# First tile's last keys copied in front of the second tile's by GpSimd, with a new order of all engines

## The chip, the cores and the metric

The kernel runs on the 8 cores of one Trainium2 chip. Each core computes one batch element with the same program; no core talks to another. The time is the device time of the slowest core, in microseconds (us).

## The reference

The input is `x` of shape (8, 256, 128). An attention layer comes first, then six post-norm layers that share nothing but the running `x`:

```
attn:   q, k, v = x W + b for 16 heads of 64; scores = q k^T / 8
        softmax over the QUERY axis (axis=2); out = concat(attn v) @ l_w.T + l_b
        then x = layernorm(x + out)
layer:  qkv = x @ Wqkv[l];  q = l2norm(q) * q_scale, k = l2norm(k) * k_scale
        q, k rotated by cos/sin tables (with a position scale)
        windows of 32 queries; each sees its own 32 keys and the 32 before them,
        masked to keys j with i-32 <= j <= i; softmax; times v; @ Wo
        x1 = x + that;  xn = layernorm(x1)*g + b
        hg = xn @ W1 + b1;  a, gate = split(hg);  x = x1 + (a * gelu(gate)) @ W2 + b2
final:  layernorm(x + x after the first attention)
```

All data are float32; only the additive mask goes through the matrix engine as bfloat16.

## The kernel before

The 256 tokens of a core are two tiles of 128 tokens. The text calls them **tile a** (t = 0) and **tile b** (t = 1). Windows do not end at the tile border: the first window of tile b needs the last 32 keys and values of tile a. So the key buffer of tile b, `kT[1]`, has 32 columns in front of its 128, and they hold the last 32 keys of tile a. `kT` is laid out per pair of heads: head 0 of a pair on partitions 0 to 63 in one slot, head 1 on partitions 64 to 127 in the other, and the rest is zero, so that one matmul gives the scores of both heads.

The 16 heads are done in two halves of 8. In each layer the steps of a tile are, with the lines of the kernel before:

- `project_qk` j = 0..3 (L742): q of half 0, k of half 0, q of half 1, k of half 1, each into a PSUM bank; `project_v` 0, 1 (L751).
- ScalarE `square` j (L980); VectorE `sum_squares` j (L1210) and `rotate` j (L1202, L1204); GpSimd `add` j (L569), `guard` h (L575), three `norm_step` h (L583, L586, L589), `scale_qk` j (L595); ScalarE `guess_norm` h (L1016 to L1020) between guard and norm steps. Half h of the norm needs j = 2h and 2h+1.
- TensorE `turn_qk` j (L757, four transposes), ScalarE `store_qk` j (L989 for q, L996 and L997 for k).
- TensorE `mask` h (L770) and `score` h (L781); VectorE `maxima` h (L1214) and `shift` h (L1220); ScalarE `exp` h (L1003); `turn_p` h, `store_turned` P h (L1009); TensorE `weigh` h (L801); VectorE `sum_weights`, `recip_sums`, `norm_context` h (L1226, L1231, L1238); `turn_c` h, `store_turned` C h; `project_out` h (L819).
- `residual` (L1244), `deviations` (L720), `square_dev` (L959 to L963), `dev_step` (L1159 to L1166), `normal` (L1173), `turn_xn` (L724), `gain` (L1249), `up` (L828: gates, then factors), `gelu` (L1027), `hidden` (L1256), `down` (L837), `next_x` (L1262).

The attention ahead of the layers has its own functions, ending in 1, with a list of calls per engine.

Nothing is scheduled at run time. Every engine runs its instructions in one fixed order. For the six layers the order of each engine comes from tables of "beats": a step of layer l, tile t, stands at beat `table[stage][t][index] + 8000*l + 2292*t`, and an engine issues its steps in the order of their beats. There is one table for the first layer, one for the four middle layers and one for the last. So layer l+1 of tile a starts while layer l of tile b is unfinished. A step waits for its inputs on semaphores. SyncE issues all loads and the transfers of V into the window layout (`lay_out_v` L525, L527, `cross_v` L514), in its own order, again by beats.

ScalarE reads functions from tables; `use_table` (L888) loads another table only where the function before came from another one. A layer of the middle has four loads: to the gelu table and back, once per tile.

Where the last keys of tile a are written in the kernel before, they come from PSUM, by ScalarE, in the midst of `store_qk` of tile a:

```
for a in range(2):
    rows = slice(64 * a, 64 * a + 64)
    if t == 0:
        nc.scalar.copy(kT[1][rows, chunks, a, 0:WINDOW], source[rows, :, PARTS - WINDOW:PARTS])   # L996
    last = nc.scalar.copy(kT[t][rows, chunks, a, front[t]:front[t] + PARTS], source[rows])        # L997
```

Of the kernel before, what the change touches and what calls it, by code (L numbers as in the profile page):

```python
# [21 lines left out]
PARTS = 128  # L22
# [6 lines left out]
HALF_PAIRS = PAIRS // 2  # L29
LAYERS = 6  # L30
WINDOW = 32
# [43 lines left out]
PROJECT_V = (  # L75
    ((-133, -80), (-2372, -1631)),
    ((901, 1414), (709, 1417)),
    ((1210, 2032), (-185, 35)))
TURN_QK = (
# [3 lines left out]
MASK = (  # L83
    ((-79, 579), (-962, 2254)),
    ((2583, 2952), (1505, 4032)),
    ((2100, 3505), (1411, 1618)))
SCORE = (
    ((125, 1330), (-156, 3099)),
    ((3334, 3734), (2984, 4041)),
    ((2276, 3639), (1619, 2710)))  # L90
SHIFT = (
    ((-1448, -223), (2594, 3551)),
    ((2739, 5357), (4225, 5503)),
    ((3973, 6369), (4151, 4215)))
TURN_P = (
    ((597, 1935), (2035, 3336)),
    ((3744, 3828), (4024, 4344)),
    ((2714, 4033), (2712, 4091)))
PV = (
    ((1333, 2133), (3256, 5614)),  # L100
    ((3825, 4015), (4141, 5411)),
    ((2912, 4578), (3962, 7154)))
TURN_C = (
    ((2128, 2137), (3667, 6119)),
    ((4010, 5949), (4457, 6153)),
    ((4459, 6399), (4224, 7168)))
WO_AT = (
    ((2192, 2497), (6227, 6238)),
    ((6170, 6304), (6224, 6234)),
    ((5777, 9454), (7169, 7170)))  # L110
CENTRE = (
    (4482, 6293),
    (6430, 6478),
    (9464, 7177))
TURN_XN = (
    (5581, 6918),
    (6463, 6974),
    (9479, 7700))
UP = (
    ((5661, 5684), (7840, 7852)),  # L120
    ((6663, 6676), (7631, 7635)),
    ((9993, 10009), (7738, 9737)))
DOWN = (
    (6013, 8227),
    (6821, 7730),
    (12709, 11342))
SQUARE = (
# [3 lines left out]
STORE_V = (  # L131
    ((924, 2730), (612, 2447)),
    ((956, 2689), (946, 1565)),
    ((1682, 2139), (482, 500)))
STORE_QK = (
# [1222 lines left out]
```

## Time and profile before

| | us |
|---|---|
| median of 3 runs | 292.55 (292.15 to 292.8) |
| profiled execution, its own time | 291.0 |
| its span on the slowest core | 289.2 |
| spans of the 8 cores | 288.2 to 289.2 |
| TensorE busy | 270.5 |
| VectorE busy | 221.8 |
| ScalarE busy | 218.0 |
| GpSimd busy | 148.0 |

The span is the time from the first to the last instruction of a core; the time of the execution is 1.8 us more. Busy time of TensorE is modelled from pipelined matmuls, so a busy TensorE may still have small gaps between groups. "Released by" names what ended an engine's idle time.

### The profile page before, as it was taken

The page shows a single profiled execution, that of the slowest core. Times are in us where ns is not written, and L with a number is a line of the kernel's source. Part 1 is how long each engine was busy: PE and PEld are TensorE (multiplying, and loading weights), DVE is VectorE, ACT ScalarE, POOL GpSimd, SP SyncE. Part 2 cuts the span into 40 slices and gives each one's busy share as a digit, 9 for nine tenths or more (in the row PEclk, how much of TensorE's full clock was granted, in tenths as well). Part 3 has the DMA queues.
Part 4 walks back from the last instruction along what each step waited for, and adds up shares of the span by engine and source line. Part 5 has one row for each costly group of instructions (what it writes and reads, how often), then busy time and mean ns, then how long its engine had stood idle before and what let it go on. Part 6 is the DMA issues. An engine that isn't in the chain of part 4 may idle for free.

```text
span 289.2 us, 7531 instructions; the slowest of 8 cores (288.2 to 289.2 us)
## 1 busy us (share of the span) xinstructions
PE 270.5 (94%) x2796; PEld 188.7 (65%) x2796; DVE 221.8 (77%) x491; ACT 218.0 (75%) x528; POOL 148.0 (51%) x209
## 2 busy tenths in 40 slices
PE   8999998989899998999998999989999899989983
PEld 6665573458755586855686566966558775557982
DVE  1377747987778996799967889877999679977566
ACT  3598846786769977689967799766997759896473
POOL 9500094996037990169930579602799108894000
PEclk9999999999999999999999999999999999999998
DMA  6999500417101748005863028670059100294000
GB/s 165 280 303 294 180 2 0 117 30 169 55 0 43 195 122 223 18 2 129 209 184 107 0 52 216 172 186 1 2 141 222 35 2 0 73 221 116 2 0 18
DMA packets 17894, 31.00 MB, mean 107 GB/s; under 512 B 2881, under 2 KB 4673, under 8 KB 17858
## 3 DMA queue, kind: packets, MB, share of 16 engines
q1 hardware_dynamic: 17712, 30.48, 39.9%
q8 instruction: 22, 0.36, 0.6%
q14 instruction: 14, 0.11, 0.2%
q10 hardware_dynamic: 146, 0.04, 0.1%
HBM read 19.37 MB, written 0.13 MB: 67 GB/s over the span
## 4 chain that ended last, share of the span: by engine, by line
PE 60%; ACT 12%; DVE 12%; POOL 6%; issue 5%; SPq 2%; DMA 1%; DVEq 0%; ACTq 0%; POOLq 0%
PE psT L757 9%; PE psA L742 5%; PE psC L819 4%; PE psB L801 4%; POOL arena L569 4%; PE psB L781 4%; PE psC L757 4%; PE psA L781 3%; PE psC L658 3%; PE psC L751 3%; PE psB L742 2%; PE psA L801 2%; ACT arena L980 2%; PE psA L828 2%; ACT L888 2%
## 5 line engine op out<-in xcount | busy, mean ns | idle before, releaser
L569 POOL TENSOR_TENSOR arena<-arena 128x512 f32<-128x512 f32 x48 | 61.1, 1274 | 74.3 <-DVE arena L1204 74.2
L595 POOL TENSOR_TENSOR arena<-arena,rn 128x512 f32<-128x512 f32 x48 | 49.9, 1043 | 2.4
L757 PE MATMUL psT<-ident,arena 128*128 128x128 f32 x288 | 42.2, 276 | 2.0 <-POOL arena L595 2.0
L757 PEld LDWEIGHTS psT<-ident,arena 128*128 128x128 f32 x288 | 32.3, 141 | 15.7 <-POOL arena L595 6.3
L888 ACT ACT_TABLE_LOAD x25 | 32.1, 1283 | 3.0 <-DVE arena L1063 2.6
L1210 DVE TENSOR_REDUCE n<-arena 128x8 f32<-128x512 f32 x48 | 31.6, 677 | 0.6 <-ACT arena L980 0.5
L997 ACT COPY kT<-psT 64x512 f32<-64x512 f32 x48 | 27.9, 582 | 1.9 <-PE psT L757 1.7
L742 PE MATMUL psA<-wqkv,XS 128*128 128x512 f32 x48 | 25.6, 618 | 1.2 <-DVE XS L1262 0.6
L742 PE MATMUL psB<-wqkv,XS 128*128 128x512 f32 x48 | 25.1, 608 | 0.6 <-DVE arena L1204 0.6
L819 PEld LDWEIGHTS psC<-arena,rest 128*128 128x128 f32 x192 | 23.2, 192 | 2.6 <-issue 2.6
L751 PE MATMUL psC<-wqkv,XS 128*128 128x512 f32 x48 | 24.5, 593 | 0.0
L819 PE MATMUL psC<-arena,rest 128*128 128x128 f32 x192 | 24.4, 276 | 0.0
L1202 DVE TENSOR_TENSOR arena<-psA,tables 128x512 f32<-128x512 f32 x24 | 16.5, 686 | 9.0 <-ACT arena L980 7.5
L1226 DVE TENSOR_REDUCE sums<-arena 128x8 f32<-128x512 f32 x24 | 16.3, 679 | 5.1 <-ACT arena L1003 5.0
L565 POOL TENSOR_TENSOR tables<-rotary,scales 128x512 f32<-128x512 f32 x6 | 7.4, 1269 | 24.9 <-DVE Vs L1093 24.9
L980 ACT ACTIVATE arena<-psA 128x512 f32<-128x512 f32 x24 | 14.2, 596 | 7.2 <-PE psA L742 7.2
L989 ACT COPY arena<-psT 128x512 f32<-128x512 f32 x24 | 14.0, 585 | 5.7 <-PE psT L757 5.6
L1009 ACT COPY arena<-psC 128x512 f32<-128x512 f32 x24 | 14.0, 585 | 5.2 <-PE psC L757 4.6
L1003 ACT ACTIVATE arena<-arena 128x512 f32<-128x512 f32 x24 | 15.3, 636 | 3.1 <-DVE arena L1220 2.9
L1202 DVE TENSOR_TENSOR arena<-psB,tables 128x512 f32<-128x512 f32 x24 | 16.5, 686 | 0.3
L980 ACT ACTIVATE arena<-psB 128x512 f32<-128x512 f32 x24 | 14.4, 600 | 3.0 <-PE psB L742 2.8
L1009 ACT COPY arena<-psT 128x512 f32<-128x512 f32 x24 | 14.0, 589 | 3.2 <-PE psT L757 3.0
(131 smaller groups left out, 611.5 us busy)
## 6 DMA issues: line engine op xcount, KB each, us to landing
wqkv<-wqkv_dram SPq DMA_DIRECT2D x36, 256.0 KB, 5.4
Vw<-arena SPq DMA_DIRECT2D x72, 128.0 KB, 2.4
rest<-rest_dram SPq DMA_DIRECT2D x12, 256.0 KB, 5.1
rest<-rest_dram SPq DMA_DIRECT2D x6, 341.0 KB, 7.4
Vw<-arena SPq DMA_DIRECT2D x24, 64.0 KB, 2.0
rest<-rest_dram SPq DMA_DIRECT2D x6, 192.0 KB, 4.0
scales<-scales_dram SPq DMA_DIRECT2D x1, 768.0 KB, 12.6
arena<-vw_dram SPq DMA_DIRECT2D x2, 256.0 KB, 6.9
```

The lines of the kernel that those rows point to most:

```text
L569: nc.gpsimd.tensor_tensor(qs[t][j], qs[t][j], qc[t][j % 2], ALU.add).then_inc(added[t], 1)
L595: nc.gpsimd.tensor_tensor(heads(qs[t][j]), heads(qs[t][j]), rn[t][:, HALF_HEADS * j:HALF_HEADS * j + HALF_HEADS].unsqueeze(2) .to_broadcas ...
L742: nc.tensor.matmul(psAB[t][j % 2][:, :], XS[:, l, tokens(t)], wqkv[:, l % 2, at:at + HALF], start=True, stop=True).then_inc(proj_done[t], 1)
L751: nc.tensor.matmul(psC[t][:, :], XS[:, l, tokens(t)], wqkv[:, l % 2, at:at + HALF], start=True, stop=True).then_inc(projv_done[t], 1)
L757: mm = nc.tensor.transpose(bank[:, 128 * c:128 * c + 128], source[:, 128 * c:128 * c + 128], ident[:, :])
L819: mm = nc.tensor.matmul(psC[t][:, 0:128], rest[:, l % 2, WO + DIM * c:WO + DIM * c + DIM], cT[t][:, c, :], start=c == 0, stop=c == PAIRS - 1)
L888: nc.scalar.preload_act_table_set(name)
L980: nc.scalar.activation(squares[t][j % 2], psAB[t][j % 2][:, :], ACT.Square).then_inc(squared[t], 1)
L997: last = nc.scalar.copy(kT[t][rows, chunks, a, front[t]:front[t] + PARTS], source[rows])
L1009: nc.scalar.copy(dst, bank[:, :].rearrange("p (c t) -> p c t", t=PARTS)).then_inc(stored, 1)
L1202: nc.vector.tensor_tensor(heads(qc[t][j % 2]), heads(bank[:, :]), cos.unsqueeze(1).to_broadcast([PARTS, HALF_HEADS, HEAD]), ALU.mult).then ...
L1210: nc.vector.tensor_reduce(n2[t][:, HALF_HEADS * j:HALF_HEADS * j + HALF_HEADS], heads(squares[t][j % 2]), AX.X, ALU.add).then_inc(summed[t ...
```

## The change

1. `store_qk` of tile a no longer writes into `kT[1]`. It makes two ScalarE copies instead of four for each half of the heads, and no longer waits for the scores of the layer before.
2. A new GpSimd step `copy_front(l, h)` copies the last 32 columns of `kT[0]` to the first 32 of `kT[1]`, both in SBUF, for one half of the heads: 128 partitions, 4 pairs x 2 slots x 32 columns = 256 numbers each. It waits until tile a's keys of this half are stored, and until tile b's scores of the layer before are done.
3. `score` of tile b waits for that step instead of tile a's store.
4. Every beat table has new numbers, and so have the lists of calls of the first attention.

```diff
+            def copy_front(l, h):
+
+                _, _, stored, n = turn_at(l, 0, f"k{h}")
+                pool.wait_ge(stored, n + 1)
+                need(pool, scored[1], 2 * l)
+                chunks = slice(HALF_PAIRS * h, HALF_PAIRS * h + HALF_PAIRS)
+                nc.gpsimd.tensor_copy(kT[1][:, chunks, :, 0:WINDOW], kT[0][:, chunks, :, PARTS - WINDOW:PARTS]).then_inc(front_stored, 1)
+
...
+                if t == 0 and s in FRONT[c]:
+                    copy_front(l, FRONT[c].index(s))
...
-                for k in reversed(range(t + 1)):
-                    _, _, stored, n = turn_at(l, k, f"k{h}")
-                    pe.wait_ge(stored, n + 1)
+                _, _, stored, n = turn_at(l, t, f"k{h}")
+                pe.wait_ge(stored, n + 1)
+                if t == 1:
+                    pe.wait_ge(front_stored, 2 * l + h + 1)
...
-                if t == 0:
-                    need(act, scored[1], 2 * l)
                 for a in range(2):
                     rows = slice(64 * a, 64 * a + 64)
-                    if t == 0:
-                        nc.scalar.copy(kT[1][rows, chunks, a, 0:WINDOW], source[rows, :, PARTS - WINDOW:PARTS])
                     last = nc.scalar.copy(kT[t][rows, chunks, a, front[t]:front[t] + PARTS], source[rows])
...
+FRONT = (
+    (8165, 11136),
+    (6052, 10684),
+    (15416, 15674))
```

The new tables and lists, written out as orders. A letter is the tile, a number the index of the step; a minus sign marks the layer before. A middle layer, from the last steps of the old layer on:

```
TensorE before: qk0a turnC1b- qk1a WO0b- WO1b- qk2a centreb- v0a qk3a turnXNb- v1a upb- downb- turnqk0a mask0a | qk0b qk1b turnqk1a mask1a v0b qk2b turnqk2a
                score0a turnqk3a qk3b v1b score1a turnP0a turnqk0b mask0b weigh0a turnP1a turnqk1b turnC0a weigh1a score0b turnqk2b turnC1a
                WO0a turnqk3b WO1a turnP0b mask1b score1b centrea | weigh0b turnXNa turnP1b upa turnC0b downa weigh1b
TensorE after:  qk0a turnC1b- qk1a WO0b- WO1b- qk2a centreb- v0a qk3a turnXNb- turnqk0a upb- downb- mask0a v1a | qk0b turnqk1a qk1b v0b qk2b turnqk2a
                score0a turnqk3a qk3b mask1a score1a turnP0a v1b turnqk0b weigh0a turnP1a turnqk1b mask0b turnC0a weigh1a score0b turnqk2b mask1b turnC1a
                WO0a turnqk3b WO1a turnP0b score1b centrea | weigh0b turnXNa turnP1b upa turnC0b downa weigh1b
ScalarE before: square1a guess0a sqdevb- square2a storeV0a GELU square3a gelub- EXP storeV1a guess1a storeQK0a square0b square1b storeQK1a storeV0b
                square2b storeQK2a guess0b storeQK3a square3b exp0a storeV1b storeP0a storeQK0b exp1a guess1b storeP1a storeQK1b ...
                exp0b storeQK3b storeP0b sqdeva exp1b GELU gelua storeP1b EXP storeC0b
ScalarE after:  square1a EXP guess0a sqdevb- square2a GELU storeV0a square3a gelub- EXP guess1a storeQK0a square0b storeV1a storeQK1a square1b
                square2b storeQK2a guess0b storeQK3a exp0a storeV0b square3b storeP0a storeV1b exp1a storeQK0b guess1b storeP1a storeQK1b ...
                exp0b storeQK3b storeP0b sqdeva exp1b GELU gelua storeP1b storeC0b
VectorE before: ... sumsq2b max0a shift0a rotate2b sumsq3b max1a shift1a sumw0a recip0a normC0a ...
VectorE after:  ... sumsq2b max0a shift0a rotate2b max1a shift1a sumsq3b sumw0a recip0a normC0a ...
GpSimd before:  ... scale0a add1a add2a guard1a scale1a norm1a add3a scale2a scale3a guard0b add0b norm0b add1b scale0b add2b guard1b scale1b norm1b
                scale2b add3b scale3b
GpSimd after:   ... scale0a add1a scale1a add2a guard1a norm1a add3a scale2a scale3a guard0b add0b norm0b add1b scale0b scale1b FRONT0a guard1b add2b norm1b
                scale2b add3b scale3b FRONT1a
SyncE before:   ... cross_v lay_out_v(a), loads, lay_out_v(b), loads
SyncE after:    ... loads, lay_out_v(a), loads, cross_v lay_out_v(b), loads
```

GELU and EXP are table loads; norm0b and norm1a stand for three steps each, the last of which may change places with an add. In the last layer GpSimd runs FRONT0a between the first and the second norm step of tile b's half 0, and FRONT1a at its very end; TensorE has `turn_p` 0 of tile b and `weigh` 1 of tile a both ahead of `score` 1 of tile b (before: `turn_p` 0 behind it), all loads of `rest` stand ahead of the V transfers of that layer, and its `up` is gates a, gates b, factors a, factors b (before: gates a, factors a, gates b, factors b). In the first layer `normal` of tile a and `up` of tile a come earlier by one step each (ahead of `shift` 1 of tile b on VectorE, of `turn_p` 1 of tile b on TensorE). In the first attention the value projection and the key and query projections of single heads change places by one or two.

## Rows read from the trace of the kernel before

**Rows 1.** The page: busy time, share of the span and instructions of each engine.

```profile
PE 270.5 (94%) x2796; PEld 188.7 (65%) x2796; DVE 221.8 (77%) x491; ACT 218.0 (75%) x528; POOL 148.0 (51%) x209
```

**Rows 2.** Windows: length; PE, PEld, DVE, ACT, POOL busy; granted clock; DMA.

```profile
119.90:158.80 38.90, 37.33 (x424) 26.22 (x424) 32.57 (x68) 31.31 (x70) 21.75 (x32) 1.00 0.44 117
...
236.60:262.00 25.40, 24.19 (x202) 14.55 (x205) 21.04 (x41) 21.92 (x51) 20.41 (x31) 1.00 0.39 90
```

**Rows 3.** Chain of waits, a middle layer. Start us, us, what.

```profile
130.85 1.12 PE psA L742 x2
131.97 0.86 PE psB L742 x2
132.83 0.44 PE psT L757 x4
...
150.72 0.43 PE psC L720 x2
...
157.89 1.07 PE psA L742 x2
```

**Rows 4.** Timeline of ScalarE, middle layer. Start us, us, engine, line, operation, [idle before].

```profile
123.61 0.22 ACT L1016 ACTIVATE log_n<-n 128x16 f32<-128x16 f32 x1 [1.62 <-POOL n L575]
...
133.36 0.25 ACT L996 COPY kT<-psT 64x128 f32<-64x128 f32 x1
...
134.88 0.59 ACT L973 COPY arena<-psC 128x512 f32<-128x512 f32 x1
...
143.50 1.17 ACT L997 COPY kT<-psT 64x512 f32<-64x512 f32 x2
144.70 0.59 ACT L1009 COPY arena<-psT 128x512 f32<-128x512 f32 x1
```

**Rows 5.** Timeline of VectorE, middle layer.

```profile
130.08 0.71 DVE L1262 SCALAR_TENSOR_TENSOR XS<-psT,cols,XR 64x128 f32<-64x128 f32 x2
...
133.85 1.27 DVE L1210 TENSOR_REDUCE n<-arena 128x8 f32<-128x512 f32 x2
...
142.45 0.69 DVE L1238 TENSOR_TENSOR arena<-psA,rinv 128x512 f32<-128x512 f32 x1 [0.17 <-PE psA L801]
```

**Rows 6.** Timeline of TensorE, middle layer.

```profile
129.88 0.60 PE L757 MATMUL psT<-ident,arena 128*128 128x128 f32 x4
...
138.88 1.08 PE L781 MATMUL psB<-kT,arena 128*32 128x128 f32 x32
...
147.56 0.60 PE L757 MATMUL psT<-ident,arena 128*128 128x128 f32 x4
```

**Rows 7.** Timeline of GpSimd, middle layer.

```profile
146.32 1.04 POOL L595 TENSOR_TENSOR arena<-arena,rn 128x512 f32<-128x512 f32 x1
```

**Rows 8.** One line's instructions on GpSimd: duration ns min/median/max.

```profile
L586 POOL TENSOR_SCALAR guess<-guess x24: 257/258/263, 49.2 to 258.2; 128x16 f32<-128x16 f32 x24
...
L558 POOL MEMSET kT<- x2: 1804/2020/2236, 0.8 to 2.6; 128x2048 f32 x1, 128x2560 f32 x1
...
L595 POOL TENSOR_TENSOR arena<-arena,rn x48: 1040/1042/1052, 51.0 to 262.3; 128x512 f32<-128x512 f32 x48
```

**Rows 9.** Timelines of the last layer: table load, scale, score, gates.

```profile
238.70 1.28 ACT L888 ACT_TABLE_LOAD   x1
240.31 0.22 ACT L1016 ACTIVATE log_n<-n 128x16 f32<-128x16 f32 x1 [0.33 <-POOL n L575]
...
262.33 1.04 POOL L595 TENSOR_TENSOR arena<-arena,rn 128x512 f32<-128x512 f32 x1
...
265.48 1.08 PE L781 MATMUL psB<-kT,arena 128*32 128x128 f32 x32
...
280.66 0.88 ACT L1027 ACTIVATE gate<-psA,cols 128x128 f32<-128x128 f32 x3 [0.45 <-PE psA L828]
```

**Rows 10.** Chain of waits, the last layer's V transfer.

```profile
253.84 3.91 DMA Vw<-arena
```

**Rows 11.** Timeline of ScalarE, first layer.

```profile
77.20 0.88 ACT L1027 ACTIVATE gate<-psA,cols 128x128 f32<-128x128 f32 x3
```

More of the change, by code:

```diff
@@ L99 @@
+    ((3833, 4017), (3895, 4144)),
+    ((2577, 3434), (1942, 6350)))
 PV = (
[L100 to L102 removed]
+    ((2000, 3251), (2760, 4624)),
+    ((3889, 4640), (4101, 5163)),
+    ((3393, 4767), (4775, 6517)))
 TURN_C = (
[L104 to L106 removed]
+    ((3246, 3277), (3103, 5536)),
+    ((4591, 5015), (4732, 5545)),
+    ((3413, 8113), (6358, 7038)))
@@ L107 @@
 WO_AT = (
-    ((2192, 2497), (6227, 6238)),
-    ((6170, 6304), (6224, 6234)),
-    ((5777, 9454), (7169, 7170)))
+    ((3700, 3721), (5851, 5873)),
+    ((5047, 6150), (5694, 5931)),
+    ((8049, 9330), (7039, 7040)))
 CENTRE = (
-    (4482, 6293),
-    (6430, 6478),
-    (9464, 7177))
+    (4168, 6854),
+    (6388, 6166),
+    (9338, 7132))
 TURN_XN = (
-    (5581, 6918),
-    (6463, 6974),
-    (9479, 7700))
+    (5273, 6939),
+    (6400, 7090),
+    (9439, 7149))
 UP = (
-    ((5661, 5684), (7840, 7852)),
@@ L179 @@
+    ((5157, 6337), (5578, 5614)),
+    ((5905, 7089), (5051, 5301)))
 NORM_CTX = (
-    ((-223, 132), (3675, 5253)),
-    ((5364, 6328), (5982, 6134)),
-    ((6405, 6509), (4399, 4413)))
+    ((2294, 3570), (3940, 5504)),
+    ((5164, 6388), (5599, 5781)),
+    ((5955, 7263), (5275, 5496)))
 RESID = (
-    (5061, 6372),
-    (7760, 6408),
-    (6725, 4496))
+    (5232, 6303),
+    (7305, 6284),
+    (7797, 5505))
 NORMAL = (
-    (5929, 6768),
-    (8061, 6805),
-    (8195, 6610))
+    (5389, 6681),
@@ L191 @@
+    (7772, 6659),
+    (8579, 7068))
 GAIN = (
-    (5939, 7007),
-    (8084, 6986),
-    (9230, 7160))
+    (5832, 6904),
+    (7785, 6961),
+    (9437, 7149))
 HIDDEN = (
-    (5981, 7693),
-    (8329, 7361),
-    (9454, 7163))
+    (6250, 7245),
+    (7979, 7335),
+    (9443, 7152))
 OUT = (
-    (5987, 7740),
-    (8347, 7767),
-    (9460, 11567))
+    (6351, 8669),
+    (7980, 8027),
+    (9456, 7997))
 ADD = (
[3 rows of a table removed]
[3 rows of a table added]
 SCALE_QK = (
[3 rows of a table removed]
-LAST_CENTRE = (6004, 6929)
-LAST_SQUARE_DEV = (6116, 3856)
-LAST_NORMAL = (8374, 12139)
@@ L240 @@
+    ((7336, 7729, 7772), (6509, 6613, 6615)),
+    ((7809, 7814, 8411), (6183, 6684, 6849)))
+LAST_DEV_STEPS = ((5396, 5400, 5542), (3300, 3516, 7165))
 LAY_OUT_V = (
-    (11392, 10221),
-    (5028, 2966),
-    (-2373, 2858))
+    (15685, 13794),
+    (8166, 5909),
+    (8068, 5820))
 CROSS_V = (
-    9164,
-    2735,
-    -4978)
-LOAD_REST = (-2542, 4641, 5011, 5214)
-LOAD_WQKV = (10285, 10555, 10637, 10738, 10940, 10958)
+    13247,
+    5897,
+    5788)
+LOAD_REST = (107, 170, 189, 8057)
+LOAD_WQKV = (13669, 13779, 13793, 13859, 13896, 13971)
@@ L688, in _ @@
             context1(1)
+            project1(5)
             project1(6)
```

173 lines of the change are left out of this document (85 added, 88 removed), and 54 rows, old and new, of tables (ADD, NORM_STEPS, PROJECT_QK, ROTATE).

## The prediction

> **What bounds the kernel now.** I read the page's busy times first: TensorE is busy for 94% of the span, ScalarE 75%, GpSimd 51% [rows 1]. The windows say the same by stage: in a middle layer of 38.90 us TensorE is busy 37.33, ScalarE 31.31 and VectorE 32.57; only in the last layer is GpSimd as full as VectorE (20.41 and 21.04 of 25.40) [rows 2]. So 1 us taken from ScalarE is worth nothing by itself. The chain of waits shows where it could be worth something. One period of a middle layer has three stretches [rows 3]:
>
> - P, the 11.9 us up to 130.85 (38.90 less the other two) from the first projection of tile a to that of tile b. It runs through square, rotate, add, guard, guess, and then a serial queue on ScalarE: tile b's `square_dev`, square, V store, table load, square, gelu, then `hidden` and `next_x`.
> - Q, 130.85 to 150.72 (19.9 us): TensorE in its order, from the projection of tile b to `deviations` of tile a. By the groups' own spacing (a projection 0.86, a turn 0.44) its work is 18.9 us: six projections 5.2, twelve turns 5.3, three masks 0.7, six groups of scores and weighings 5.9, two output projections 1.8, so at most 1.0 us of small waits is to be had here.
> - R, 150.72 to 157.89 (7.2 us): normalisation and feed-forward of tile a, a chain over ScalarE, VectorE and TensorE.
>
> A gain must shorten one of these; four middle layers repeat it.
>
> **The removed copies.** A store of tile a's keys with the small copies holds ScalarE from 133.36 to 134.88, 1.52 us; a store without them takes 1.20 us (143.50 to 144.70) [rows 4]. So a small copy costs 0.16 us of ScalarE's time, not the 0.25 of its row: neighbours overlap. Four per layer, 24 in all: 0.64 us per layer, 3.8 in all, off an engine with slack. The page "ScalarE: Activation LUTs" of the Trainium skill (section "What ACT_TABLE_LOAD costs") says that back-to-back ACTIVATEs overlap by about 93 ns; the rows agree (0.25 less 0.09 is 0.16), and by it the saving is the same.
>
> **The added copies.** The trace has no one-input GpSimd copy of 256 numbers. From below: 0.26 us for 16 numbers; from above: 1.04 us for two inputs of 512. A third row lies nearest in kind: the clearing of `kT` took 1.80 us for 2048 columns and 2.24 for 2560, 0.84 ns per column [rows 8]. 0.26 + 240 x 0.84 ns = 0.46; I take 0.5 us and keep 0.26 to 1.04. The Trainium skill, "GPSIMD Engine Reference", section 3.1, gives a best loop of 1.8 cycles per element at 1.2 GHz; by that estimate 256 numbers need 0.38 us besides the start. No row shows it.
>
> Where they stand in a middle layer: FRONT1a comes last. `scale_qk` 3 of tile b ends at 147.36 [rows 7] and the scores that need the copy start near 149.7, so 2.3 us cover it. FRONT0a stands behind scale1b, ahead of guard1b, add2b, norm1b, scale2b, add3b and scale3b, and pushes all of these. scale2b has 0.8 us to spare, but scale3b (147.36) has 0.2 before TensorE turns it at 147.56 [rows 6, 7].
>
> **Stretch P after.** The load of the exp table moves from behind `storeP1b` to between square1a and guess0a. ScalarE idles there for 1.62 us, until 123.61, waiting for guard0a [rows 4]; a load takes 1.28. The last layer of the kernel before has just this order: load at 238.70, guess at 240.31 still waiting 0.33 for GpSimd [rows 9]. Cost 0. The second load and `storeV0a` change places, same sum. Turn of q0a now precedes tile b's `up`, in a hole. But v1a moves behind tile b's `down`. Before, turn 0.44 and mask 0.22 stand there from 129.88 [rows 6] and TensorE waits for `next_x` (130.08 + 0.71 = 130.79 [rows 5]); after, mask 0.22 and v1a 0.86 last until 130.96. **+0.1 us per layer.**
>
> The same page and section of the skill say that a switch to another set also costs a drain of about 1.38 us, 2.66 us in total. That would leave 1.04 us uncovered in every layer. In the trace the engine was ready for the next function 1.3 us after the load began, so I go by the row.
>
> **Stretch Q after**, walked with the durations above, tile by tile:
>
> - ScalarE has guess1a at 130.45 (before: behind a V store), storeQK0a 131.1, square0b 132.0, storeV1a 132.5, storeQK1a 133.0 to 134.2, then square1b, ready 134.80. Before, `sum_squares` 1b could follow 0b without a gap (133.85, two of them, 1.27 us [rows 5]); now it waits until 134.80 and rotate1b starts at 135.4. VectorE runs 0.35 us late from here.
> - storeV0b moved behind exp0a, so k1a is stored at 138.26 and score1a starts at 138.3 instead of 138.88 [rows 6]. That is 0.6 us gained. But v1b (0.86) and mask0b (0.22), which stood ahead of the score or of weigh0a, are now paid behind it, while mask1a (0.22) is paid before. weigh0a starts at 141.14 against 141.30, with 0.22 of mask still owed: level.
> - normC0a (142.45 [rows 5]) comes at 142.75 because VectorE is late; turnC0a then waits 0.2 us. weigh1a 143.95, score0b 144.87 (before 144.72), WO0a 147.0, turnqk3b 147.88 (scale3b: FRONT0a's 0.5 less the 0.15 hole before 146.32, so about 147.7), WO1a, turnP0b, score1b 149.74 when tile b's keys are stored (147.88 + 0.64 + 1.20). Before 149.64.
>
> The stretch starts 0.1 late and ends 0.1 late: the gain at score1a is spent on work that only moved. Stretch R has the same order and the same chain: 0. A middle layer: +0.1, four of them: **+0.4**.
>
> **First layer and first attention.** GpSimd is the bound early in the first layer; FRONT0a stands behind add2b where the scales of tile b have slack of its size. `normal` of tile a now precedes shift1b, so exp1b and the load behind it end 0.25 later and gelu of tile a starts at 77.45 instead of 77.20 [rows 11]: +0.2. In the first attention TensorE runs without a hole in both orders; the projection of head pair 5 now comes behind the first contexts, which then wait some 0.1 for the first scaled V: +0.1. **+0.3.**
>
> **Last layer.** Here GpSimd is the bound for 15 us. Its last scale ended at 263.37 (262.33 + 1.04 [rows 9]); with FRONT0a and one wait for guess1b it ends near 264.05. TensorE then turns it, does turnP0b and weigh1a and reaches score1b at 265.75 instead of 265.48 [rows 9]: +0.3. In return turnP0b (0.44) is done already, and from score1b to the end the path is score, maximum, shift, exp, turn, weighing, some 0.45 shorter than the queue before: -0.45. The V transfer that the chain shows at 3.91 us [rows 10], slowed by weight loads between its pieces, now goes after them all: first weighing no longer waits for it, but GpSimd's scale0b is later still, so nothing comes of it. In the end part both gates are computed ahead of the factors, so gelu of tile b no longer waits 0.45 [rows 9]; VectorE's `hidden` for tile a starts 0.3 later, net -0.2. **-0.35.** A surplus gelu load of 1.28 behind ScalarE's last step is beside VectorE's last steps and the output transfer: 0.
>
> **Sum.** +0.4 +0.3 -0.35 = +0.35 us on the profiled execution (291.0, span 289.2). The median of the runs is 1.55 above that execution, and I move it by the same amount: 292.55 + 0.35 = 292.9 us. A measurement of this kernel tells 0.2% (0.6 us) from no change; this is inside.
>
> **Rivals.**
>
> 1. *Faster: the small waits in Q close.* My walk puts 0.1 to 0.2 us of error on each meeting of two engines, and four layers multiply it. For it: 1.0 us of small waits per layer exists, scores waiting for keys among them, and ScalarE loses 0.64. Against it: late VectorE. If half of the waits go, 4 x (-0.5 + 0.1), and the -0.35 of the last layer and 0.3 of the first stand: -1.65, 290.9 us.
> 2. *Slower: FRONT0a holds up scale3b.* Place: GpSimd between scale1b and scale3b. At the upper bound of 1.04, scale3b ends at 148.2 and turnqk3b starts 0.35 later in each middle layer, +1.4; in the first and last layer another 0.5 each. +2.4 on the forecast: 295.3 us. It decides from a copy of about 0.7 us on. For it: 32-column pieces with gaps; against: one input, half the size.
> 3. *Slower: the late VectorE costs more than 0.2 per layer*, as its 0.35 reaches shift and exp of both tiles: 4 x 0.35, 294.3 us.
> 4. *Slower: the exp load is not covered* (the skill's drain). From rows the price is at most one load, 4 x 1.28 = 5.1: 298.0 us. By the page's figure it would be 4 x 1.04, 297.1. The trace speaks against it at 238.70.
>
> Chances: forecast (within 0.2%) 0.40; rival 1 0.35; rival 2 0.13; rival 3 0.10; rival 4 0.02. Faster 0.35, same 0.40, slower 0.25. The forecast's own range is 292.0 to 293.6. The range for 8 in 10 goes from 290.4 (rival 1 with a little more) to 294.8 (most of rivals 2 and 3).
>
> **What would show it.** Middle layer 39.0 us long by the distance of L742's first groups; 0.1 longer in P and none in Q. The two small-copy rows gone from ScalarE (24 fewer), GpSimd's copy at 0.5 us, 12 of them. square1b behind storeQK1a, and VectorE waiting 0.3 for it. score1a 0.6 earlier relative to projection 0b, weigh0a level. No idle time behind the exp load other than the wait for guard0a. Last layer: scale3b 0.7 later, score1b 0.3 later, end of the output projection 0.15 earlier. The prediction is wrong if the period of a middle layer moves by more than 0.2, for that alone gives 0.8 us, or if the copy takes over 0.7.

## The result, and the profile after

The changed kernel takes 294.26 us (median of 6 runs; the profiled one took 295.52), the kernel before 292.68 in the same session. The ratio is 1.0064, 95% interval 1.0037 to 1.0091: slower by 0.64%, some 1.9 us. (One of the six runs took 311.6 us, with a lower clock on two cores of one die; the ratio leaves it out.) The forecast was 292.9, "within 0.2%". The range of 290.4 to 294.8 holds the result. "No change" does not hold: the interval lies above 1.002.

The page of the changed kernel, busy times [rows 1]:

```profile
PE 271.6 (92%) x2796; PEld 190.4 (65%) x2796; DVE 221.1 (75%) x491; ACT 214.5 (73%) x505; POOL 152.0 (52%) x221
```

ScalarE has 23 instructions fewer (24 small copies gone, one table load more) and 3.5 us less work; GpSimd has 12 copies more. The change does what it says. But the cores, which all took 288.2 to 289.2 us before, no longer agree. The span and the mean granted clock of all cores after:

```profile
core 0: 291.4 us, clock 0.991
core 1: 289.1 us, clock 0.997
core 2: 289.5 us, clock 0.998
core 3: 291.7 us, clock 1.000
core 4: 289.8 us, clock 0.998
core 5: 293.7 us, clock 0.989
core 6: 289.9 us, clock 0.998
core 7: 291.3 us, clock 0.991
```

So there are two questions: what costs every core some 0.9 us, and what costs cores 0, 3, 5 and 7 up to 4 us more. The time of the kernel is that of the slowest core.

**Every core: the middle layers.** The steadiest mark is `next_x` of tile b on VectorE. Before, two of them stand 38.90 us apart: 130.08 [rows 5] and

```profile
168.98 0.71 DVE L1262 SCALAR_TENSOR_TENSOR XS<-psT,cols,XR 64x128 f32<-64x128 f32 x2
```

After (core 1, a quiet one):

```profile
129.23 0.34 DVE L1274 SCALAR_TENSOR_TENSOR XS<-psT,cols,XR 64x128 f32<-64x128 f32 x1
...
168.36 0.72 DVE L1274 SCALAR_TENSOR_TENSOR XS<-psT,cols,XR 64x128 f32<-64x128 f32 x2
```

39.13 us. On all 8 cores the three distances between the `next_x` of the four middle layers are 38.87 to 38.90 before and 39.12 to 39.14 after. The passage, the next distance, in which tile a already runs in the order of the last layer, went from 38.88 to 39.34. In these two kernels it all repeats to 0.03 us, so single profiles can weigh what a time of the slowest core can't. TensorE after, core 1, from tile a's first scores to the first weighing (start, duration, engine, line; the bracket is idle time before and what ended it):

```profile
134.63 1.08 PE L797 MATMUL psA<-kT,arena 128*32 128x128 f32 x32
135.64 0.66 PE L772 MATMUL psT<-ident,arena 128*128 128x128 f32 x4
136.14 1.02 PE L757 MATMUL psB<-wqkv,XS 128*128 128x512 f32 x2
137.00 0.38 PE L785 MATMUL psB<-band_h,ident_h 128*128 128x512 bf16 x1
137.56 1.08 PE L797 MATMUL psB<-kT,arena 128*32 128x128 f32 x32 [0.18 <-ACT kT L1009]
138.57 0.65 PE L772 MATMUL psC<-ident,arena 128*128 128x128 f32 x4
139.09 1.13 PE L766 MATMUL psC<-wqkv,XS 128*128 128x512 f32 x2
140.05 0.60 PE L772 MATMUL psT<-ident,arena 128*128 128x128 f32 x4
140.58 1.08 PE L817 MATMUL psA<-Vw,arena 128*32 128x128 f32 x32
```

score1a (137.56) stands 7.45 us behind projection 0b (130.11), against 8.03 before [rows 3, 6]: 0.58 earlier, as forecast. But it now waits 0.18 us for its keys. ScalarE shows why: the store starts only when turnqk3a, which stands behind score0a, is done, and takes its two copies.

```profile
135.77 0.22 ACT L1032 ACTIVATE guess<-guess 128x16 f32<-128x16 f32 x1
136.34 1.17 ACT L1009 COPY kT<-psT 64x512 f32<-64x512 f32 x2 [0.35 <-PE psT L772]
```

And GpSimd's first copy of the layer, with idle time behind it:

```profile
140.22 0.40 POOL L603 COPY kT<-kT 128x256 f32<-128x256 f32 x1
140.96 0.25 POOL L580 TENSOR_SCALAR n<-n 128x16 f32<-128x16 f32 x1 [0.34 <-DVE n L1222]
```

One more wait is new: `weigh0b` waits 0.46 us for its V transfer (core 1, at 151.01), and did not before. It costs nothing here, for behind it TensorE waits for `xn` of tile a in both kernels, 0.52 us after and 1.05 before.

**Some cores: a lower clock in the first layer.** TensorE of core 5 after; core 1 has the same two holes:

```profile
52.53 0.66 PE L772 MATMUL psT<-ident,arena 128*128 128x128 f32 x4 [0.48 <-POOL arena L608]
54.54 0.66 PE L772 MATMUL psT<-ident,arena 128*128 128x128 f32 x4 [1.35 <-ACT arena L1005]
55.00 1.91 PE L757 MATMUL psA<-wqkv,XS 128*128 128x512 f32 x2
...
57.27 1.61 PE L797 MATMUL psA<-kT,arena 128*32 128x128 f32 x32
```

Behind them a pair of projections takes 1.91 us and scores 1.61; on core 1 1.02 and 1.08. The windows (length; PE, PEld, DVE, ACT, POOL busy; granted clock; DMA) say that it is the clock. Core 5:

```profile
53.00:56.00 3.00, 1.65 (x8) 0.88 (x7) 3.00 (x6) 2.66 (x9) 3.00 (x8) 0.83 0.45 102
56.00:59.00 3.00, 3.00 (x37) 1.51 (x36) 1.82 (x4) 1.00 (x2) 3.00 (x4) 0.60 0.71 203
```

Cut in stretches of 2 us, the clock reaches 0.50 to 0.55 on cores 0, 5 and 7 (the 1.2 GHz level) and is 1.00 on the other five and on all eight before. The cores with the lower clock reach the first `next_x` of tile b at 92.3 to 93.1 us, the others at 90.1 to 91.0 (before: 90.3 to 91.2).

**Some cores: the V transfer in the last layer.** Core 5 after:

```profile
268.78 1.08 PE L797 MATMUL psB<-kT,arena 128*32 128x128 f32 x32
271.26 1.08 PE L817 MATMUL psA<-Vw,arena 128*32 128x128 f32 x32 [1.40 <-DMA Vw<-arena]
```

weigh0b now follows right behind score1b and waits 1.40 us for tile b's V transfer (1.45 on core 3, nothing on the other six). From `next_x` of the last middle layer to the end these two cores need 43.9 us, the six others 42.3 (before: 42.36 to 42.46 on all). Over all nine profiles with this order of the last layer, a wait of over 1 us stands there on 8 of 72 cores.

For a quiet core that adds up to 3 x 0.24 + 0.46 in the layers, -0.12 in the last one, 0 in the first: +1.06 us. Core 5 has 2.5 us from the clock and 1.6 from the transfer on top. In each of the six timed runs at least two cores ended more than 2 us behind the fastest one.

### The profile page after: what moved, and what is told of

It reads as the page before. It is cut to its first block, busy times and chain, and to the rows that moved or that the text cites. A ratio compares the mean times of both kernels' runs of the same rounds, so it can differ in the third digit from the quotient of the medians.

```text
span 293.7 us, 7520 instructions; the slowest of 8 cores (289.1 to 293.7 us)
## 1 busy us (share of the span) xinstructions
PE 271.6 (92%) x2796; PEld 190.4 (65%) x2796; DVE 221.1 (75%) x491; ACT 214.5 (73%) x505; POOL 152.0 (52%) x221
## 4 chain that ended last, share of the span: by engine, by line
PE 72%; ACT 11%; DVE 6%; issue 3%; DMA 3%; SPq 2%; POOL 1%; ACTq 0%; DVEq 0%; POOLq 0%
PE psT L772 10%; PE psA L757 8%; PE psC L835 7%; PE psC L766 5%; PE psB L757 4%; PE psB L817 4%; PE psA L797 4%; PE psB L797 4%; PE psT L853 3%; PE psC L673 3%; ACT kT L1009 3%; PE psC L772 3%; PE psA L844 3%; ACT csq L975 2%; PE psA L817 2%
## 5 line engine op out<-in xcount | busy, mean ns | idle before, releaser
L772 PE MATMUL psT<-ident,arena 128*128 128x128 f32 x288 | 44.0, 277 | 2.8 <-POOL arena L608 1.4
L757 PE MATMUL psA<-wqkv,XS 128*128 128x512 f32 x48 | 26.5, 635 | 0.3 <-DVE XS L1194 0.3
```

Source lines behind the costliest of these rows:

```text
L757: nc.tensor.matmul(psAB[t][j % 2][:, :], XS[:, l, tokens(t)], wqkv[:, l % 2, at:at + HALF], start=True, stop=True).then_inc(proj_done[t], 1)
L772: mm = nc.tensor.transpose(bank[:, 128 * c:128 * c + 128], source[:, 128 * c:128 * c + 128], ident[:, :])
```

## The experiments

There are twelve kernels. Five differ from the kernel before or after in one thing (copy only, order only, hole filled, turn k first, copy twice); five move two or three steps together, or one and fill the hole (last layer, v1a ahead, v1a and its store, v1b early, square first); two are combinations. The five without a ratio ran once, for their profile: from them only the period is used. Ratios are to the kernel before on the same chip (its medians there were 293.78, 294.84, 291.48 and 294.52 us, so times of different groups are not compared). "Period" is the distance between two `next_x` of tile b in the middle layers, a mean over the cores.

| kernel | period, us | ratio (interval) |
|---|---|---|
| before | 38.89 | 1 |
| changed | 39.13 | 1.0064 (1.0037 to 1.0091) |
| copy only | 38.92 | 1.0010 (0.9983 to 1.0037) |
| order only | 39.46 | 1.0184 (1.0142 to 1.0226) |
| hole filled | 39.13 | 1.0048 (1.0024 to 1.0073) |
| last layer | 39.13 | 1.0092 (1.0063 to 1.0122) |
| turn k first | 40.02 | |
| v1a ahead | 40.52 | |
| copy twice | 39.13 | |
| first combination | 41.41 | 1.0378 (1.0338 to 1.0417) |
| v1a and its store | 39.14 | |
| v1b early | 39.46 | |
| second combination | 39.47 | 1.0085 (1.0052 to 1.0119) |
| square first | 39.20 | 1.0063 (1.0049 to 1.0077) |

### Copy alone, order alone

Copy alone: the tables of before with GpSimd's copy in them.

```diff
-                    if t == 0:
-                        nc.scalar.copy(kT[1][rows, chunks, a, 0:WINDOW], source[rows, :, PARTS - WINDOW:PARTS])
+                if t == 0 and s in FRONT[c]:
+                    copy_front(l, FRONT[c].index(s))
+FRONT = ((8641, 11543), (6924, 7501), (9876, 17658))
```

> The GpSimd copy alone, with the order of the kernel before (its tables), so ScalarE's small copies are gone and score waits for the new semaphore. Theory A (the loss lies in the new order: TensorE's v1b behind storeV0b in the middle layers, a longer TensorE hole in the first layer, the V transfer in the last): this kernel is as fast as the one before or a little faster; each small copy that goes saves ScalarE about 0.16 us, most of it off the path: 291.8 to 292.9 us, ratio 0.997 to 1.001, period of a middle layer 38.8 to 38.95 us, granted clock 1.00 in the first layer on all cores. Theory B (the copy itself, its wait or GpSimd's use of the shared port costs the time): ratio 1.004 to 1.009 as for the changed kernel, period 39.1 us.

294.23 us against 293.78, ratio 1.0010, period 38.92 (38.87 to 38.97), granted clock 1.00 from 45 us on, so in the whole first layer, on all cores.

Order alone: the new tables, with ScalarE's small copies kept and no GpSimd copy.

```diff
+                    if t == 0:
+                        nc.scalar.copy(kT[1][rows, chunks, a, 0:WINDOW], source[rows, :, PARTS - WINDOW:PARTS])
-                if t == 0 and s in FRONT[c]:
-                    copy_front(l, FRONT[c].index(s))
```

> The new order alone: ScalarE makes the small copies from PSUM as before, GpSimd copies nothing. Theory A (the order loses): as slow as the changed kernel or slower by part of the small copies, since the new order stands score1 closer behind its store: ratio 1.006 to 1.012, period of a middle layer 39.1 to 39.5 us, and the TensorE hole of 1.3 us in the first layer with a clock below 0.85 on some cores. Theory B (the copy loses): ratio 0.998 to 1.002, period 38.9 us.

299.86 us, ratio 1.0184, period 39.46. Theory A holds on both: the order loses, the copy does not. The ratio of the second is above theory A's 1.006 to 1.012, though. In its profile the last layer takes 42.8 us instead of 42.3 on the quiet cores, and three cores wait 1.10 to 1.51 us for the V transfer. More than that: in the new order the copy is worth 0.33 us per middle layer (39.46 less 39.13), which is the length of the two small copies of one store of keys (0.16 each, as forecast from [rows 4]); in the old order it is worth nothing (38.89 and 38.92). TensorE of the order alone, core 4:

```profile
139.90 0.38 PE L783 MATMUL psB<-band_h,ident_h 128*128 128x512 bf16 x1
140.60 1.08 PE L794 MATMUL psB<-kT,arena 128*32 128x128 f32 x32 [0.32 <-ACT kT L1010]
```

The hole ahead of score1a is 0.32 instead of 0.18, and score1a starts 8.65 us behind `next_x` of tile b instead of 8.33 (137.56 less 129.23 in the rows above). Up to turnqk3a no group of TensorE is later than in the changed kernel; from score1a to `deviations` of tile a every group is 0.33 later. So in the new order a layer hangs on ScalarE's stores of keys, and lengthening them by 0.32 lengthens the layer by as much; in the old order it does not hang on them. Two things were lengthened at once, however: square1b stands behind the first store of keys, and VectorE's wait for it grew from 0.28 to 0.61 us. This run does not tell the two apart; `square first` below takes the second one away.

### Copy made twice

```diff
+                nc.gpsimd.tensor_copy(<the same copy>).then_inc(front_extra, 1)
+                pool.wait_ge(front_extra, 2 * l + h + 1)
                 nc.gpsimd.tensor_copy(<the copy>).then_inc(front_stored, 1)
```

> The changed kernel with each of GpSimd's 12 copies made twice, the second behind a wait for the first (the same values; the semaphore for TensorE comes after the second). Theory A (a copy is off the path by 0.3 us and more in the middle layers, where 0.34 us of idle time stands behind the first copy of each layer): GpSimd has 24 copies of 0.40 us, and the period of a middle layer stays at 39.13 to 39.2 us. Rival B (the copy stands on the path to the scale of tile b): the period rises by 0.4 to 0.9 us, to 39.5 to 40.0 us.

24 copies of 0.40 us, and the period stays at 39.13 (39.15 on core 1). The copy is covered. This bears on rival 2 of the prediction: even 0.8 us of copying, above its point of 0.7, holds up nothing in the middle layers. One core shows something else, TensorE of core 1 in the last layer:

```profile
271.10 1.08 PE L819 MATMUL psA<-Vw,arena 128*32 128x128 f32 x32 [1.92 <-DMA Vw<-arena]
272.12 1.97 PE L837 MATMUL psC<-arena,rest 128*128 128x128 f32 x8
273.88 1.06 PE L774 MATMUL psT<-ident,arena 128*128 128x128 f32 x4
```

Behind a wait of 1.92 us for the V transfer the output projection takes 1.97 instead of 1.06 or 1.16, the turn 1.06 instead of 0.60. The granted clock of this core is 0.82 from 271 to 273 us and 0.50 from 273 to 275, so the wait was followed by the lower level, and the core needs 46.1 us for the last layer instead of 42.3.

### Hole filled

```diff
+                if l == 0 and t == 0 and s == TURN_QK[0][0][1]:
+                    stay_busy(psT[1], 6)
                 if s in TURN_QK[c][t]:
```

> The changed kernel with six matmuls without use put into TensorE's hole of 1.35 us ahead of the turn of q and k of tile a's second half in the first layer (the result is not touched). Theory A1 (the hole sets off the fall of the granted clock there on cores 0, 5 and 7): the clock between 53 and 59 us is 1.00 on all eight cores, next_x of the first layer ends within 0.3 us on all cores, the slowest core gains 0.5 to 1.5 us: 292.9 to 293.8 us, ratio 1.001 to 1.004. Rival A2 (the clock falls there for another reason, such as the load of the stretch behind it): the clock still falls to 0.6 to 0.85 on some cores and the time stays at 294.3 us, ratio 1.005 to 1.008.

TensorE of core 5, where the hole of 1.35 us was (each of the six matmuls shows as two instructions):

```profile
53.25 0.66 PE L772 MATMUL psT<-ident,arena 128*128 128x128 f32 x4 [0.48 <-POOL arena L608]
53.74 1.50 PE L633 MATMUL psT<-warm 128*128 128x128 f32 x12
55.26 0.63 PE L772 MATMUL psT<-ident,arena 128*128 128x128 f32 x4
55.73 1.02 PE L757 MATMUL psA<-wqkv,XS 128*128 128x512 f32 x2
```

The clock is 1.00 from 53 to 59 us on all 8 cores. Over all profiles: with the new order and the hole open, 19 of 64 cores (8 kernels) fall to 0.57 or less in a stretch of 2 us there; with it filled, 0 of 32 (4 kernels); with the old order 0 of 16 (2 kernels). (On two chips some of cores 4 to 7 show 0.81 there, on one with the hole open, on the other with it filled; that alone is not counted.) So the hole sets off the fall, on about three cores in ten. Rival A2 is out. The time is another matter: 1.0048 against 1.0064, intervals that overlap, and `square first` with the same filling has 1.0063. What the filling is worth in the median is not settled; on this chip cores 0 to 3 are on average 1.3 to 2.7 us behind the others already when the first layer ends, in every kernel (their clock is at 0.81 for 15 us of the first attention, that of the others for 6 or 7), and that hides it. The expectation of 1.001 to 1.004 was missed.

All kernels with a ratio together say a little more. Take from the measured loss of each what its quiet cores lose from the first `next_x` of tile b to the end. What is left is 0.8 us (changed), 1.3 (last layer) and 2.5 (order only) with the hole open, 0.3, 0.5, 0.5 and 0.0 in the four kernels with the hole filled, and 0.2 in copy only. The intervals of the ratios are 0.4 to 1.2 us wide to each side, so this fits the hole as a cost in the median and does not prove it.

### Last layer

```diff
-    ((3393, 4767), (4775, 6517)))     PV, last layer
+    ((3393, 4767), (5758, 6517)))
-    ((1611, 2623), (476, 858)))       STORE_V, last layer
+    ((1611, 2623), (476, 809)))
```

> The changed kernel with two steps of the last layer moved: TensorE's weigh of tile b's first half behind the first half of tile a's output projection, and ScalarE's store of tile b's second values ahead of its store of q and k of the first half. Theory A (the V transfer lands too late for weigh0b on some cores): no wait of 1.4 us for the V transfer on any core, and the end from next_x of layer 4 takes 47.0 to 47.4 us on all cores instead of up to 48.9; the median gains 0.2 to 0.8 us: 293.5 to 294.1 us. Rival (the wait is only moved: the later q and k store delays score0b by the 0.6 us of the store, and the end comes as late): 47.6 to 48.2 us on all cores, time 294.3 to 295.0 us.

No core waits for the V transfer any more, and all eight need 42.6 us for the last layer: 0.35 more than a quiet core of the changed kernel. TensorE, core 5:

```profile
267.30 1.08 PE L797 MATMUL psB<-kT,arena 128*32 128x128 f32 x32
268.40 1.16 PE L835 MATMUL psC<-arena,rest 128*128 128x128 f32 x8
269.49 1.08 PE L817 MATMUL psA<-Vw,arena 128*32 128x128 f32 x32
```

The exposure is gone, at a price on every core, and the time (ratio 1.0092) is no better; the gain of theory A did not come. The rival was right in kind and too high in size (0.6 us expected, 0.35 measured).

### Turn of k first, v1a ahead

The two reversals that the trace suggested for the middle layers.

```diff
-    ((1445, 2468, 3579, 3665), ...    TURN_QK, middle layers
+    ((1445, 2468, 3579, 3661), ...
```

> The changed kernel with TensorE's turn of k, second half, tile a, put ahead of score0a in the middle layers instead of behind it; all else as changed. Theory A (0.14 of the 0.24 us that a middle layer lost is the hole of 0.18 us ahead of score1a: the store of k onto ScalarE starts as soon as that turn is done, 0.35 us late, and the two half stores take 1.17 us): the store starts 0.3 to 0.5 us earlier against score1a, the hole is gone and the period of a middle layer falls from 39.13 to 38.93 to 39.02 us. Rival (the hole is only moved, since score0a now comes 0.5 us later and VectorE's max0a behind it): period 39.1 to 39.3 us.

Both theories missed: 40.02 us. TensorE, core 0:

```profile
136.69 0.60 PE L772 MATMUL psT<-ident,arena 128*128 128x128 f32 x4
138.11 0.63 PE L772 MATMUL psT<-ident,arena 128*128 128x128 f32 x4 [0.82 <-ACT arena L1005]
```

turnqk3a writes the bank that turnqk2a has just filled, and must wait for ScalarE to empty it. score0a between the two had hidden this.

```diff
-    ((1184, 1846), ...                PROJECT_V, middle layers
+    ((1184, 1440), ...
-    ((1445, ...                       TURN_QK, middle layers
+    ((1600, ...
```

> The changed kernel with v1a back ahead of tile b's up step and the turn of q's first half back behind its down step in the middle layers, as before the change. Theory A (the other 0.10 us of a middle layer is that v1a and the mask behind down b take 1.08 us where the way over next_x b needs less): the period falls from 39.13 to 39.00 to 39.06 us. Rival (that stretch is bound by the chain over gain b and next_x b, and its order costs nothing): period 39.11 to 39.15 us.

40.52 us, again outside of both. TensorE of core 3, then ScalarE:

```profile
168.85 1.13 PE L766 MATMUL psC<-wqkv,XS 128*128 128x512 f32 x2 [1.11 <-ACT arena L989]
```

```profile
166.92 1.28 ACT L904 ACT_TABLE_LOAD   x1
168.21 0.59 ACT L989 COPY arena<-psC 128x512 f32<-128x512 f32 x1
```

v1a waits for storeV0a, which the new order has put behind the table load. That is why v1a had to go behind `down` b: a place on one engine binds the place on another.

### v1a together with its store

```diff
 (as before, and)
-    ((1801, 2976), ...                STORE_V, middle layers
+    ((1620, 2976), ...
```

> As the run in which v1a went back ahead of tile b's up step, and now ScalarE's store of tile a's first values goes with it, from behind the table load for gelu to ahead of it. Theory A (v1a waited 1.11 us for that store, since both use one PSUM bank and the store stood behind a table load of 1.28 us; with the store ahead the wait is gone, and the order behind down b is again as short as before the change): period of a middle layer 39.00 to 39.06 us. Rival (the stretch is no shorter, its 0.10 us come from somewhere else): 39.11 to 39.2 us.

39.14 us: the rival. Core 2:

```profile
169.45 0.38 PE L785 MATMUL psA<-band_h,ident_h 128*128 128x512 bf16 x1
169.98 1.13 PE L757 MATMUL psA<-wqkv,XS 128*128 128x512 f32 x2 [0.15 <-DVE XS L1274]
170.94 0.60 PE L772 MATMUL psT<-ident,arena 128*128 128x128 f32 x4
```

The first projection of tile b does start 0.10 us earlier behind `turn_xn` b (4.57 against 4.67), but it then occupies TensorE for 0.96 us instead of 0.86, as it does before the change, since it follows a mask and a wait and not another projection. Cut behind that projection, stretch P is 12.88 us long here, in the changed kernel and in the kernel before. My +0.10 there was real by its mark and worth nothing.

### v1b early

```diff
-    (..., (657, 1569)),               PROJECT_V, middle layers, tile b
+    (..., (657, 1428)),
-    (..., (1761, 1890)),              STORE_V
+    (..., (1408, 1890)),
```

> The changed kernel with tile b's v1 projected between the last projection of q and k and the mask ahead of score1a, so that TensorE has 0.96 us of work in the 0.18 us hole that it has there, and ScalarE's store of tile b's first values moved up into its own idle time of 0.38 us ahead of the third square of tile b, to free the bank; middle layers only. Theory A (0.14 to 0.18 us of a middle layer is that hole): no hole ahead of score1a, period 38.93 to 39.02 us. Rival (score1a, now 0.8 us later, makes max1a and exp1a late, and with them the weigh step of tile a's second half): period 39.13 to 39.5 us.

The hole ahead of score1a is gone, and the period is 39.46, as the rival said. VectorE, core 4:

```profile
139.52 0.69 DVE L1226 TENSOR_REDUCE nm<-psB 128x8 f32<-128x512 f32 x1 [0.36 <-PE psB L797]
```

max1a waits for the later score1a, and all that VectorE and ScalarE do behind it comes 0.3 to 0.45 later. The hole was the small side of a squeeze between TensorE's queue and VectorE's.

### Square first

```diff
-    (..., (676, 1373, 1553, 1860)),   SQUARE, middle layers, tile b
+    (..., (676, 1363, 1553, 1860)),   and the hole of the first layer filled
```

> The changed kernel with ScalarE's square of tile b's second group put ahead of its two stores of k of tile a's first half in the middle layers, where it stood before the change, and six matmuls without use in the first layer's hole; all else as changed. Theory C (a middle layer is set by VectorE, which between 2.6 and 17 us after next_x b has no idle time but the 0.28 us that it waits for this square, so that wait is the 0.24 us lost): VectorE's wait is gone and the period falls from 39.13 to 38.85 to 38.95 us; ratio to before 0.999 to 1.002, in the middle layers 0.9 us less than with the hole filled alone. Theory A (the middle layer is set by TensorE, whose hole of 0.18 us ahead of score1a hangs on the store of k's second half, which this edit does not touch): VectorE's wait is gone, its later waits grow by as much, the hole stays and the period is 39.10 to 39.15 us; ratio 1.004 to 1.006.

Theory C falls: with the wait for the square gone, the period is not shorter. VectorE no longer waits 0.28 for the square, and waits 0.32 for score1a instead (core 1):

```profile
142.69 0.69 DVE L1228 TENSOR_REDUCE nm<-psB 128x8 f32<-128x512 f32 x1 [0.32 <-PE psB L797]
```

The period even grows, to 39.20. The first store of keys now stands behind the square, and turnqk2a, which writes the bank that this store empties, starts 0.16 later (5.03 us behind `next_x` b instead of 4.87). Theory A had the hole of 0.18 right, which stays, but not the period: it said 39.10 to 39.15. VectorE's late start is not what the layer lost.

### Two combinations

The first joins `turn k first`, `v1a ahead` (without its store), the filling and an earlier storeV1b in the last layer.

```diff
+ TURN_QK middle a (1600, 2468, 3579, 3661); PROJECT_V middle a (1184, 1440)
+ PROJECT_V last a (1271, 1440); TURN_QK last a (1600, ...); STORE_V last b (476, 809)
```

> The changed kernel with all that the runs so far point to: the turn of k's second half ahead of score0a and v1a ahead of tile b's up step in the middle layers, the latter in the last layer too, six matmuls without use in the first layer's hole, and in the last layer ScalarE's store of tile b's second values ahead of its store of q's first half. Theory A: period 38.85 us in the middle layers (0.28 less than changed), 0.2 to 0.3 us less again at the passage to the last layer, no core with a lower clock in the first layer: 1.2 to 1.4 us below the kernel with the hole filled alone, so 294.2 to 294.7 us where that took 295.7 and before 293.8; ratio 0.999 to 1.003. Rival (the gains of a layer are eaten by waits for the V transfer and for xn, of which 0.46 and 0.52 us stand in each layer): period 39.1 us, ratio 1.004 to 1.006.

41.41 us: 39.13 + 0.89 + 1.39, the two losses added, and outside of both expectations. At the passage, where v1a was moved without its store as well, TensorE waits 1.59 us on all cores; on two of them the clock falls to 0.50 behind it, and their passage takes 43.3 us instead of 41.9. The second joins `v1a and its store`, `v1b early`, the filling and the same store.

```diff
+ PROJECT_V middle (1184, 1440), (657, 1428); TURN_QK middle a (1600, ...); STORE_V middle (1620, 2976), (1408, 1890)
+ PROJECT_V last a (1271, 1440); TURN_QK last a (1600, ...); STORE_V last (1438, 2623), (476, 809)
```

> Both of these moves in the middle layers, v1a and its bank's store moved the same way at the passage to the last layer, six matmuls without use in the hole of the first layer, and in the last layer ScalarE's store of tile b's second values ahead of its store of q's first half. Theory A (the parts add up: 0.10 and 0.18 us of a middle layer, 0.2 to 0.3 us at the passage, less 0.18 us for the store in the last layer): period 38.85 us, 1.0 to 1.3 us below the kernel with the hole filled alone, no clock below 1.00 in the first layer from the hole and no wait over 0.5 us for the V transfer: ratio to before 0.997 to 1.002. Rival (the parts don't add up, since each moves what the other waits for): period 39.0 us or more, ratio 1.003 to 1.006.

39.47: 39.13 + 0.01 + 0.33, as the rival said in kind, with a ratio (1.0085) above its 1.003 to 1.006. Two cores wait 0.75 and 0.99 us for the V transfer, where no wait over 0.5 was expected. No combination beats the kernel before; the best with the new copy is the old order, ratio 1.0010.

## Where the prediction held and where it failed

The measured median lies in the stated range, but not for the reasons that the range was made of. Its upper end stood for rivals 2 and 3, a slow copy and a late VectorE, and neither of them occurred. A loss in stretch Q and losses on single cores, which no term held, took their place and happened to stay below 294.8. That is luck, and so is it that rival 3's 294.3 us is nearly the measured time. By its own sign the prediction is wrong: it named a period that moves by more than 0.2 us, and the period moved by 0.24.

- **The copy** (forecast 0.5 us, bounds 0.26 to 1.04): 12 of them, 391 to 402 ns on core 1. The bounds held and the value was 0.1 high. The Trainium skill, "GPSIMD Engine Reference", section 3.1, has a best case of about 1.8 cycles per element, by which the prediction estimated 0.38 us besides the start. The measured 0.40 us, start included, lies close to that estimate.
- **The small copies** (0.16 us each): confirmed by the 0.33 of two.
- **Stretch P** (+0.1): by its mark yes, but worth 0, as the run with v1a and its store shows. The exp load cost nothing, as forecast. ScalarE of core 1 after:

```profile
160.30 1.28 ACT L904 ACT_TABLE_LOAD   x1
161.91 0.21 ACT L1028 ACTIVATE log_n<-n 128x16 f32<-128x16 f32 x1 [0.32 <-POOL n L580]
```

  The next function is held by GpSimd, 1.61 us after the load began. The 2.66 us that the Trainium skill ("ScalarE: Activation LUTs", "What ACT_TABLE_LOAD costs") gives for load and drain do not fit between these two rows.
- **Stretch Q** (0): this step failed, and it is the main one. It took the exchange of groups for free and priced the wait for the keys at nothing. Measured 0.25 from the end of projection 0b to `deviations` of tile a (18.84 before, 19.09 after). Up to score1a the walk was right within 0.1 us: it said 138.3, and 137.56 is 138.40 on its scale (core 1 runs 0.84 earlier against projection 0b put at 130.95). From there to weigh0a it priced v1b at 0.86 and the turn behind it at 0.44; they take 0.96 and 0.53, as the rows at 139.09 and 140.05 show, because the neighbours are of another kind. So weigh0a came at 141.42 on its scale and not at 141.14, which with the mask still owed is not level, and 0.13 to 0.16 of these 0.28 us stayed up to score1b. The walk also took the wait of 0.18 for the keys without a price, as the new start of score1a: it never asked whether TensorE stood idle there. Of the 0.25, 0.18 is that hole by the row, the rest the groups' spacing; this split is read from the rows, and no run shows it by taking the hole away.
- **The 1.0 us of small waits in Q**, on which rival 1 was priced, was not there. From the start of projection 0b to `deviations` of tile a TensorE of the kernel before stands idle for 0.03 us in all. The 1.0 is the difference between a group's spacing beside its own kind, by which the work was added up, and that beside another kind.
- **Four middle layers** (+0.4): 3 x 0.24, and 0.46 at the passage to the last layer, which I had not walked on its own. Together +1.2.
- **VectorE waits for square1b**: 0.28, forecast 0.3. Rival 3, that this costs time, is not borne out (`square first`: the wait gone, the period no shorter).
- **First layer** (+0.3): 0 on the five quiet cores (90.65 on average, 90.64 before on the same cores). What was missed is the hole of 1.35 us and the clock behind it; the forecast looked at GpSimd's and ScalarE's lateness and not at what TensorE's idle time does to TensorE.
- **Last layer** (-0.35): -0.12 on quiet cores. GpSimd's last scale ends 0.35 later behind `next_x`, forecast 0.7; score1b comes 0.25 later (18.94 against 18.69 us behind `next_x` on most cores), forecast 0.3. "Nothing comes of it" was said of the V transfer for the first weighing; the order also put weigh0b of the other tile next to its own transfer, and on two cores of eight in this profile that cost 1.6 us.
- **A metric of eight cores.** The sum was made for one quiet core. For it, +0.35 was forecast and +1.06 measured; the ratio stands for about 1.9 us. The difference fits losses that hit some cores only, since with one core in three or four affected, hardly a run has none. In all six timed runs at least two cores ended more than 2 us behind the fastest; of eleven runs of the kernel before on another chip with a like clock (its median there was 291.48 us), that holds for one, and three more have one such core. That this is all of it was not shown: the filled hole did not give it back measurably.

What stays open: the hole of 0.18 us was never removed without a loss elsewhere. That the keys set the pace of a layer is shown by lengthening their store (0.32 more, 0.33 slower), not by shortening it, and that run delayed VectorE by as much. The two engines are close: whatever was moved to free one of them held up the other.

## What to carry to other kernels

When work is taken off an engine with slack, ask first whether the order has any place that waits for that engine; in the old order here the 24 copies saved on ScalarE were worth nothing, and the new order first made such a place and then fed it. Walk a changed queue with the spacing of each group beside its real neighbours (0.86 or 0.96, 0.44 or 0.53 us), and look at every place where one core in a few could be late, as the slowest of eight cores pays for it nearly every time. A move on one engine must be tried with the moves that it binds on the others (a bank's projection and its store): v1a moved without its store cost 1.4 us per layer, with it nothing.

## What the runs showed of the hardware

- A hole of 1.35 us on TensorE (1.26 on some cores), 0.66 us behind one of 0.40 to 0.71, was followed by a fall of the granted clock to 0.50 to 0.57 in a stretch of 2 us on 19 of 64 cores, and on none of 32 when it was filled. A hole of 1.21 us in the old order, without another close ahead of it, had no fall on 16 cores. The price was 1.6 to 2.5 us per core in the changed kernel, against the mean of its quiet cores.
- With the same program and the same hole the fall hit one to four of the eight cores: like holes do not give a like clock.
- A wait of 1.92 us in the last layer was followed by a granted clock of 0.50 and groups at nearly twice their duration, waits of 1.40 and 1.45 us in the same place were not (output projection 1.16 us). A wait of 1.59 us in the first combination was followed by 0.50 on two cores of eight, with no other hole close ahead of it. Waits of 1.11 us, one per middle layer with v1a ahead, never were.
- The distance between equal marks of two layers repeats within 0.04 us over the cores (0.10 in copy only), and was 39.12 to 39.15 in all four kernels with the changed middle layers, in three sessions, while the median of the kernel before moved from 291.5 to 294.8 us from session to session. The effects of single moves added up within 0.01 us.
